# Three fp32r passes for a graph block's context products, with a new order of calls and an earlier first split

## The chip, the cores and the metric

The kernel runs on one core of one Trainium2 chip. The metric is the time on the device in microseconds (us), the median of several runs. TensorE is called PE here, VectorE DVE, ScalarE ACT, GpSimd POOL and SyncE SP.

## The reference, cut to what matters

128 graphs of 128 nodes with 384 features go through two blocks, each followed by a residual addition and a layer norm. The first block is a masked attention with 12 heads. The second, which most of the change touches, has two layers:

```python
for l in range(L):                                   # L = 2
    m_left = einsum('bsh,oh->bso', h, W_left[l]);  m_right = einsum('bsh,oh->bso', h, W_right[l])
    u_left = einsum('bih,bjh->bij', h, m_left) / temper
    u_right = einsum('bih,bjh->bij', h, m_right) / temper
    u = u_left * adj_tri + u_left * diag_mask + u_right * swapaxes(adj_tri, 1, 2)
    delta_exp_u = exp(u) * adj
    attention = delta_exp_u / (sum(delta_exp_u, axis=2, keepdims=True) + 1e-10)
    h_lin = einsum('bsh,oh->bso', h, W_lin[l]) + b_lin[l]
    ctx = matmul(attention, h_lin)
    h = relu(_layer_norm(ctx, ln_a[l], ln_b[l]))
```

Everything is float32.

## The kernel before

Two graphs make a group (`G` = 2, index `b`), so there are 64 groups, and every tile holds both graphs of one group. The work of a group is cut into calls, which are spread over seven stages. One turn of the main loop, called a round here, serves seven groups at once: `ahead` (group i+1), `now` (i), `behind` (i-1), `leaving` (i-2), `last` (i-3), `past` (i-4) and `gone` (i-5). The first rounds and the last ones are unrolled, with the calls whose group does not exist left out.

Each engine has a hand-written list of calls, its `body`, and goes through it in order. The calls tell each other with semaphores that they are done. So the order of the work on an engine is exactly the order of these lines, and a call that waits holds up everything behind it on its engine. The eight PSUM banks are shared by a table, `BANK_TILES`: a PE call first waits (`take`, L997) until the tile that stood in its bank before has been copied out.

The large products are made in fp32r. Each operand is kept as a high part, rounded to fp32r, and a low part, the rest. `split_product` (L973 to L975) makes three matmuls out of one: low times high, high times low, high times high. The high parts are written by ACT (`x1T_high` L619, `h1_high` L658, the weights L580) or DVE (`split_x` L726), the low parts by POOL (`split_x` L507, `x1T_low` L532, `h1_low` L539) or DVE (the weights, L706). Four kinds of products are made on plain fp32 operands: the scores (L1023), the attention times V (L1036, `attend`), u (L1062) and the context (L1081).

For one layer `l` of the second block the calls of a group follow each other like this. `make_n` (3 calls, PE) and `copy_n` (L626, ACT) give the projected features. `make_u` (L1062, PE), `gate_u` (L831) and `add_u` (L837, both DVE) give u, and `exp_gates` (L637, L638, ACT, seven small instructions) its exponential. `weigh` (L843, DVE) multiplies with the adjacency and writes `att`. `make_hlin` (PE) and `copy_hlin` (L849, DVE) give h_lin for each graph. `context` (L1081) makes one fp32 matmul of 386 columns for each graph, 384 features and 2 columns of ones that give the row sum. `sum_rows` (L855, L860, DVE), `make_z` (L646, ACT) and `z_stats` (L865, L868, DVE), `std1_power` (L512, POOL) and `make_y` (L885, DVE) normalize. For layer 0, y is turned and goes through DRAM (`turn_y`, `park_y`, `fetch_y`), and `h1_high`, `relu_h1` (L665, ACT) and `h1_low` make the input of layer 1. For layer 1, `affine` (L549, L551, POOL), `add_x1` (L896, DVE), `norm2` and `result` finish.

The first block's part is: `split_x`, `make_qk` (3 calls of 18 matmuls), `copy_qk` (L594, L596), `make_v`, `copy_v` (L745), `scores`, `bias_scores` (L756, 3 calls for each graph), `exp_scores` (L606), `turn_probs` (L767), `park_probs` and `fetch_probs` (L383, L387, through DRAM), `attend`, `turn_o` (L774), `scale_o` (L780, L784), `add_x` (L793), `norm0`, `make_x1` (L815), `turn_x1` (L823). `make_bias` (L733, L736) builds the mask from the adjacency.

At the start SP and ACT load nine weights into tiles that are free then, ACT makes the high parts and DVE the low parts. `w_low(0, CHUNKS_QK)` stands ahead of DVE's first body. POOL sets its constants, then waits for `consts_loaded`, which counts three loads of constants that SP issues behind all weights, and only then starts its first body.

## Time and profile before

| | |
|---|---|
| time, median of 3 runs (lowest, highest) | 2534.44 us (2534.28 to 2536.55) |
| time of the profiled execution | 2537.5 us |
| its span, first to last instruction | 2535.8 us |
| mean granted TensorE clock | 0.992 |
| PE busy | 2461.4 us (97% of the span), 26624 instructions |
| DVE busy | 2034.1 us (80%) |
| ACT busy | 1599.0 us (63%) |
| POOL busy | 891.8 us (35%) |
| DMA | 531.45 MB, mean 210 GB/s |

Busy time is the union of an engine's instructions, so overlapping ones are counted once. Matmuls are pipelined: one begins before the one ahead of it has ended, and what a matmul costs in a row of matmuls is the distance from its start to the next start, not its recorded length. L numbers are lines of the kernel before. A row of waits gives for an engine's instruction what ended the idle time in front of it.

### The profile page before, as it was taken

What the parts mean: (1) busy time and instruction counts of PE and PEld (TensorE: products, weight loads), DVE (VectorE), ACT (ScalarE), POOL (GpSimd) and SP (SyncE); (2) the same over time, 40 slices, a digit from 0 to 9 for tenths busy, and PEclk for the clock granted to TensorE, in tenths of its full rate; (3) what the DMA queues carried; (4) which work ended last, traced back from release to release, by engine and by line L of the source; (5) the groups of instructions that cost most, each with busy time, mean ns of one, the idle gap of its engine ahead of it and who ended that gap; (6) DMA issues with size and microseconds to landing.
All of it is one profiled execution on the core that took longest, in us unless ns stands there. A gap on an engine that the chain in (4) does not pass through costs nothing.

```text
span 2535.8 us, 85263 instructions
## 1 busy us (share of the span) xinstructions
PE 2461.4 (97%) x26624; PEld 2301.1 (91%) x26624; DVE 2034.1 (80%) x7516; ACT 1599.0 (63%) x5532; POOL 891.8 (35%) x1038
## 2 busy tenths in 40 slices
PE   4899999999999999999999999999999999999996
PEld 4799999999999999999999999999999999999985
DVE  4778878878888788788788788788788788788774
ACT  5466567566566566566666666666666666666653
POOL 0133333333333433433433333333333333333333
PEclk9999999999999999999999999999999999999998
DMA  5777677677677777777777777777777777777762
GB/s 177 214 225 217 201 228 216 201 227 215 204 224 216 206 220 215 211 215 217 212 215 216 214 212 215 217 210 217 217 210 214 221 210 211 224 210 208 222 189 71
DMA packets 373447, 531.45 MB, mean 210 GB/s; under 512 B 107408, under 2 KB 299408, under 8 KB 373392
## 3 DMA queue, kind: packets, MB, share of 16 engines
q1 hardware_dynamic: 372528, 529.96, 70.9%
q10 hardware_dynamic: 864, 0.79, 0.1%
q8 instruction: 30, 0.49, 0.1%
q14 instruction: 25, 0.20, 0.0%
HBM read 304.09 MB, written 226.49 MB: 209 GB/s over the span
## 4 chain that ended last, share of the span: by engine, by line
PE 92%; DMA 3%; SPq 1%; DVE 1%; ACT 1%; issue 1%; POOL 1%; POOLq 0%; DVEq 0%; ACTq 0%
PE ps L973 24%; PE ps L975 23%; PE ps L974 23%; PE ps L1062 8%; PE ps L1081 6%; PE ps L1023 4%; PE ps L1036 4%; DMA probsT<-probs_area 1%; SPq L383 1%; DMA o<-o_area 1%; SPq L325 0%; DMA probs_area<-scored 0%; ACT scored L606 0%; DMA ln<-in_ln 0%; DVE scored L767 0%
## 5 line engine op out<-in xcount | busy, mean ns | idle before, releaser
L973 PE MATMUL ps<-hT_hi,w_lo 128*128 128x256 f32 x2304 | 659.0, 286 | 5.4 <-POOL hT_lo L539 5.1
L975 PE MATMUL ps<-hT_hi,w_hi 128*128 128x256 f32 x2304 | 644.6, 280 | 0.0
L974 PE MATMUL ps<-hT_lo,w_hi 128*128 128x256 f32 x2304 | 644.4, 280 | 0.0
L626 ACT ACTIVATE nT<-ps 128x512 f32<-128x512 f32 x384 | 229.9, 599 | 636.9 <-PE ps L975 635.3
L606 ACT ACTIVATE scored<-scored,neg_max 128x128 f32<-128x128 f32 x1536 | 593.9, 389 | 20.0 <-DVE inv_sum L780 15.1
L973 PEld LDWEIGHTS ps<-hT_hi,w_lo 128*128 128x128 f32 x2304 | 432.9, 188 | 23.0 <-issue 6.5
L974 PEld LDWEIGHTS ps<-hT_lo,w_hi 128*128 128x128 f32 x2304 | 434.0, 188 | 0.4
L975 PEld LDWEIGHTS ps<-hT_hi,w_hi 128*128 128x128 f32 x2304 | 433.2, 188 | 0.0
L756 DVE CUSTOM_DVE_ANT_0 scored<-ps,bias 128x128 f32<-128x128 f32 x1536 | 352.8, 285 | 60.5 <-issue 42.3
L973 PE MATMUL ps<-xT_hi,w_lo 128*128 128x256 f32 x1152 | 344.9, 299 | 31.5 <-POOL xT_lo L507 31.5
L975 PE MATMUL ps<-xT_hi,w_hi 128*128 128x256 f32 x1152 | 326.8, 284 | 0.0
L974 PE MATMUL ps<-xT_lo,w_hi 128*128 128x256 f32 x1152 | 326.8, 284 | 0.0
L638 ACT ACTIVATE u<-rolled 32x256 f32<-32x256 f32 (+3 forms) x512 | 164.1, 321 | 215.3 <-DVE rolled L837 215.3
L507 POOL TENSOR_TENSOR xT_lo<-xT_raw,xT_hi 128x768 fp32r<-128x768 f32 x64 | 124.1, 1939 | 497.5 <-DVE xT_hi L726 478.8
L606 ACT ACTIVATION_READ_ACCUMULATOR scored<-scored,neg_max 128x1 f32 x1536 | 288.8, 188 | 0.0
L973 PE MATMUL ps<-w_hi,hT_lo 128*128 128x384 f32 x768 | 277.7, 362 | 0.0
L975 PE MATMUL ps<-w_hi,hT_hi 128*128 128x384 f32 x768 | 258.7, 337 | 0.0
L974 PE MATMUL ps<-w_lo,hT_hi 128*128 128x384 f32 x768 | 258.6, 337 | 0.0
L973 PEld LDWEIGHTS ps<-xT_hi,w_lo 128*128 128x128 f32 x1152 | 219.8, 191 | 40.2 <-issue 23.9
L512 POOL TENSOR_TENSOR rstd<-var,half 128x2 f32<-128x2 f32 x128 | 88.2, 689 | 424.0 <-DVE var L805 390.0
L767 DVE STREAM_TRANSPOSE scored<-scored 128x1536 f32<-128x1536 f32 x128 | 224.2, 1752 | 7.5 <-ACT scored L606 7.2
L974 PEld LDWEIGHTS ps<-xT_lo,w_hi 128*128 128x128 f32 x1152 | 220.0, 191 | 7.9
(97 smaller groups left out, 5575.3 us busy)
## 6 DMA issues: line engine op xcount, KB each, us to landing
probs_area<-scored SPq DMA_DIRECT2D x512, 192.0 KB, 3.1
probsT<-probs_area SPq DMA_DIRECT2D x128, 768.0 KB, 5.2
xT_raw<-in_xT SPq DMA_DIRECT2D x64, 384.0 KB, 5.9
o_area<-turned SPq DMA_DIRECT2D x512, 48.0 KB, 1.7
o<-o_area SPq DMA_DIRECT2D x128, 192.0 KB, 3.1
x_nat<-in_x SPq DMA_DIRECT2D x64, 384.0 KB, 5.9
x1T_area<-turned SPq DMA_DIRECT2D x256, 96.0 KB, 2.6
x1T<-x1T_area SPq DMA_DIRECT2D x64, 384.0 KB, 3.1
```

The lines of the kernel that those rows point to most:

```text
L507: nc.gpsimd.tensor_tensor(xT_lo[:], xT_raw[:], xT_hi[:].bitcast(F32), ALU.subtract) \
L606: last = nc.scalar.activation(scored[:, b, :, n], scored[:, b, :, n], ACT.Exp, bias=neg_max[:, b, n:n + 1], scale=-1.0, accum_out=row_sum[ ...
L626: nc.scalar.activation(nT[:, p].rearrange("p b s n -> p s b n"), ps[tile][:, :].rearrange("p (s b n) -> p s b n", s=2, b=G), ACT.Identity) ...
L638: last = nc.scalar.activation(u[rows, :, a * SQ:N], rolled[rows, :, 0:N - a * SQ], ACT.Exp, scale=TEMPER)
L756: last = nc.vector.tensor_tensor_reduce(out=scored[:, b, :, n], in0=ps[tiles[h]][:, blk * N:(blk + 1) * N].rearrange("p (c q) -> p c q", q ...
L767: nc.vector.transpose(squares, squares).then_inc(probs_turned.sem, 1)
L973: nc.tensor.matmul(out_, a_lo, b_hi, start=start, stop=False)
L974: nc.tensor.matmul(out_, a_hi, b_lo, start=False, stop=False)
L975: return nc.tensor.matmul(out_, a_hi, b_hi, start=False, stop=stop)
L1023: last = nc.tensor.matmul(tiles[h][:, blk * N:(blk + 1) * N], qkT[rows, blk, 0, cols], qkT[rows, blk, 1, cols], start=True, stop=True, til ...
L1062: last = nc.tensor.matmul(tile[a * SQ:(a + 1) * SQ, b * U_COLS:(b + 1) * U_COLS], hT[:, a, b, p], nT[:, p, b].rearrange("p s n -> p (s n)" ...
L1081: nc.tensor.matmul(tile[:, 0:D + ONES], att[:, b], hlin[:, b], start=True, stop=True) \
```

## The change

The change does these things.

- The context is made by `split_product`: three fp32r matmuls of 386 columns in place of one fp32 matmul. For that, `weigh` writes its product back into `u`, ACT copies `u` to `att_hi` (`att_high`, one instruction for both graphs) and each graph's `hlin` to `hlin_hi` (`hlin_high`), DVE writes `att_lo` (`att_low`, for both graphs), and POOL writes `hlin_lo` (`hlin_low`, for each graph).
- h1: `relu_h1` now comes first, on three feature blocks as before. Then `h1_high` copies, and `h1_low` subtracts, for each graph (two instructions each in place of three), and PE waits for the half of the graph that it needs.
- POOL no longer waits for the constants ahead of its first body. `affine` waits for them in the first group, and so does `copy_hlin` on DVE.
- DVE's first `split_x` comes ahead of all low parts of the weights.
- POOL sets `rolled` to zero first, and PE makes 12 fp32 matmuls of 256 columns on these zeros before anything else (`WARM`).
- All five bodies have a new order, and `BANK_TILES` a new table. The contexts of layer 0 stand at the start of the next round. `attend(., 1)` is made in the next round, for `behind`. `make_u` of layer 1 has moved from `last` to `past`, and all of `make_v(., 0)` stands ahead of `attend(now, 0)`. On SP, `fetch_o(behind, 1)` is followed by `load_adj1` and `load_x1`, `load_x` stands ahead of `fetch_probs(now, 0)`, and `keep_x1` stands behind `fetch_probs(now, 1)`.

The core of the diff; of the bodies only PE's is shown, those of DVE, ACT, POOL and SP change in the same manner.

```diff
+WARM = 12
...
-        att = sb("att", [P, G, N])
+        att_hi = sb("att_hi", [P, G, N], F32R)
+        att_lo = sb("att_lo", [P, G, N], F32R)
         hlin = sb("hlin", [P, G, D + ONES])
+        hlin_hi = sb("hlin_hi", [P, G, D + ONES], F32R)
+        hlin_lo = sb("hlin_lo", [P, G, D + ONES], F32R)
...
-        h1T_hi_ready = events("h1T_hi_ready", FB)
+        h1T_hi_ready = events("h1T_hi_ready", G)
         h1T_ready = events("h1T_ready", 1)
-        h1T_split = events("h1T_split", 1)
+        h1T_split = events("h1T_split", G)
...
+            nc.gpsimd.memset(rolled[:], 0.0).then_inc(zeros_set, 1)
+            whole = u[:]
...
-            pool.wait_ge(consts_loaded, 48)
...
+            def hlin_low(g, l, b):
+                pool.wait_ge(hlin_hi_ready[l].sem, g.value(hlin_hi_ready[l], b + 1))
+                nc.gpsimd.tensor_tensor(hlin_lo[:, b], hlin[:, b], hlin_hi[:, b].bitcast(F32), ALU.subtract) \
+                    .then_inc(hlin_split[l].sem, 1)
...
-            def h1_low(g):
-                pool.wait_ge(h1T_ready.sem, g.value(h1T_ready, 1))
-                for f in range(FB):
-                    last = nc.gpsimd.tensor_tensor(
-                        hT_lo[1][:, f].rearrange("p (b a q) -> p a b q", b=G, a=NQ), h1T[:, :, :, f],
-                        hT_hi[1][:, f].rearrange("p (b a q) -> p a b q", b=G, a=NQ).bitcast(F32), ALU.subtract)
-                last.then_inc(h1T_split.sem, 1)
+            def h1_low(g, b):
+                pool.wait_ge(h1T_hi_ready.sem, g.value(h1T_hi_ready, b + 1))
+                cols = slice(b * N, (b + 1) * N)
+                nc.gpsimd.tensor_tensor(hT_lo[1][:, :, cols].rearrange("p f (a q) -> p a f q", q=SQ), h1T[:, :, b],
+                                        hT_hi[1][:, :, cols].rearrange("p f (a q) -> p a f q", q=SQ).bitcast(F32),
+                                        ALU.subtract).then_inc(h1T_split.sem, 1)
...
-                if not g.first:
+                if g.first:
+                    pool.wait_ge(consts_loaded, 48)
+                else:
...
-                wait_layer_before(act, g, l, att_ready, 1)
+                wait_layer_before(act, g, l, att_split, 1)
...
+            def att_high(g, l):
+                act.wait_ge(att_ready[l].sem, g.value(att_ready[l], 1))
+                wait_layer_before(act, g, l, ctx_done, G)
+                nc.scalar.activation(att_hi[:], u[:], ACT.Identity).then_inc(att_hi_ready[l].sem, 1)
+
+            def hlin_high(g, l, b):
+                act.wait_ge(hlin_ready[l].sem, g.value(hlin_ready[l], b + 1))
+                wait_layer_before(act, g, l, ctx_done, b + 1)
+                nc.scalar.activation(hlin_hi[:, b], hlin[:, b], ACT.Identity).then_inc(hlin_hi_ready[l].sem, 1)
...
-            def h1_high(g):
+            def relu_h1(g):
                 act.wait_ge(yT_moved.sem, g.value(yT_moved, 16))
-
                 if g.first:
                     act.wait_ge(consts_loaded, 48)
-                else:
-                    act.wait_ge(u_done[1].sem, g.value(u_done[1], 0))
-                    act.wait_ge(hlin_done[1].sem, g.value(hlin_done[1], 0))
                 for f in range(FB):
-                    nc.scalar.activation(hT_hi[1][:, f].rearrange("p (b a q) -> p a b q", b=G, a=NQ),
-                                         h1T[:, :, :, f], ACT.Relu, bias=ln0[:, 1, f:f + 1],
-                                         scale=ln0[:, 0, f:f + 1]).then_inc(h1T_hi_ready.sem, 1)
-
-            def relu_h1(g):
-                for f in range(FB):
-                    act.wait_ge(h1T_hi_ready.sem, g.value(h1T_hi_ready, f + 1))
                     last = nc.scalar.activation(h1T[:, :, :, f], h1T[:, :, :, f], ACT.Relu,
                                                 bias=ln0[:, 1, f:f + 1], scale=ln0[:, 0, f:f + 1])
                 last.then_inc(h1T_ready.sem, 1)
 
+            def h1_high(g):
+                act.wait_ge(h1T_ready.sem, g.value(h1T_ready, 1))
+
+                if not g.first:
+                    act.wait_ge(u_done[1].sem, g.value(u_done[1], 0))
+                    act.wait_ge(hlin_done[1].sem, g.value(hlin_done[1], 0))
+                for b in range(G):
+                    cols = slice(b * N, (b + 1) * N)
+                    nc.scalar.activation(hT_hi[1][:, :, cols].rearrange("p f (a q) -> p a f q", q=SQ), h1T[:, :, b],
+                                         ACT.Identity).then_inc(h1T_hi_ready.sem, 1)
...
-                    w_low((CHUNKS_QK, CHUNKS1)[part], (CHUNKS1, CHUNKS)[part])
+                    w_low((0, CHUNKS1)[part], (CHUNKS1, CHUNKS)[part])
                     if part == 0:
                         dve.wait_ge(consts0_loaded, 48)
                         nc.vector.tensor_scalar(bqk[:, 0], bqk[:, 0], Q_SCALE, None, ALU.mult).then_inc(bq_scaled, 1)
-                    else:
-                        dve.wait_ge(consts_loaded, 48)
-
-            w_low(0, CHUNKS_QK)
...
-                wait_layer_before(dve, g, l, ctx_done, G)
-                nc.vector.tensor_tensor(att[:], u[:], adj1[l][:], ALU.mult).then_inc(att_ready[l].sem, 1)
+                nc.vector.tensor_tensor(u[:], u[:], adj1[l][:], ALU.mult).then_inc(att_ready[l].sem, 1)
+
+            def att_low(g, l):
+                dve.wait_ge(att_hi_ready[l].sem, g.value(att_hi_ready[l], 1))
+                nc.vector.tensor_tensor(att_lo[:], u[:], att_hi[:].bitcast(F32), ALU.subtract) \
+                    .then_inc(att_split[l].sem, 1)
 
             def copy_hlin(g, l, b):
                 tile, = banks_of("hlin", (l, b))
                 dve.wait_ge(hlin_done[l].sem, g.value(hlin_done[l], b + 1))
-                wait_layer_before(dve, g, l, ctx_done, b + 1)
+                if g.first:
+                    dve.wait_ge(consts_loaded, 48)
+                wait_layer_before(dve, g, l, hlin_split, b + 1)
...
-                pe.wait_ge(att_ready[l].sem, g.value(att_ready[l], 1))
-                pe.wait_ge(hlin_ready[l].sem, g.value(hlin_ready[l], b + 1))
-                nc.tensor.matmul(tile[:, 0:D + ONES], att[:, b], hlin[:, b], start=True, stop=True) \
-                    .then_inc(ctx_done[l].sem, 1)
-
+                pe.wait_ge(att_split[l].sem, g.value(att_split[l], 1))
+                pe.wait_ge(hlin_split[l].sem, g.value(hlin_split[l], b + 1))
+                split_product(tile[:, 0:D + ONES], att_hi[:, b], att_lo[:, b], hlin_hi[:, b], hlin_lo[:, b],
+                              True, True).then_inc(ctx_done[l].sem, 1)
+
+
+            pe.wait_ge(zeros_set, 1)
+            for _ in range(WARM):
+                nc.tensor.matmul(ps[0][:, 0:GN], rolled[:, 0, 0:P], rolled[:].rearrange("p b n -> p (b n)")[:, 0:GN],
+                                 start=True, stop=True)
             pe.wait_ge(pool_consts, 1)
 
             def body(ahead, now, behind, leaving, last, past, gone):
+                if last: context(last, 0, 0)
+                if last: context(last, 0, 1)
+                if past: make_n(past, 1, 2)
+                if past: make_hlin(past, 1, 1)
                 if now: scores(now, 1)
+                if behind: attend(behind, 1)
+                if past: make_u(past, 1)
+                if now: make_v(now, 1)
                 if leaving: make_n(leaving, 0, 0)
-                if past: make_hlin(past, 1, 0)
                 if leaving: make_n(leaving, 0, 1)
                 if leaving: make_n(leaving, 0, 2)
-                if past: make_hlin(past, 1, 1)
+                if leaving: make_hlin(leaving, 0, 0)
                 if ahead: make_qk(ahead, 0)
                 if ahead: make_qk(ahead, 1)
+                if ahead: make_qk(ahead, 2)
                 if past: context(past, 1, 0)
-                if leaving: make_hlin(leaving, 0, 0)
                 if past: context(past, 1, 1)
-                if ahead: make_qk(ahead, 2)
+                if ahead: make_v(ahead, 0)
                 if leaving: make_hlin(leaving, 0, 1)
                 if leaving: make_u(leaving, 0)
                 if now: attend(now, 0)
                 if ahead: scores(ahead, 0)
+                if last: make_hlin(last, 1, 0)
                 if last: make_n(last, 1, 0)
                 if last: make_n(last, 1, 1)
-                if leaving: context(leaving, 0, 0)
-                if leaving: context(leaving, 0, 1)
-                if ahead: make_v(ahead, 0)
-                if last: make_n(last, 1, 2)
-                if ahead: make_v(ahead, 1)
-                if now: attend(now, 1)
-                if last: make_u(last, 1)```

PE, in the main loop, at the two contexts of layer 0. Before they stand behind `make_n(last, 1, 1)` (the 128x256 rows) and ahead of `make_v(ahead, 0)` (the 128x384 rows on xT):

```order
L974 MATMUL ps<-hT_lo,w_hi 128x256
L975 MATMUL ps<-hT_hi,w_hi 128x256
L997 REGISTER_ALU
L1081 MATMUL ps<-hlin,att 128x386 x2
L997 REGISTER_ALU
L973 MATMUL ps<-w_hi,xT_lo 128x384
```

Now they open the round, ahead of `make_n(past, 1, 2)`:

```order
L1013 MATMUL ps<-hlin_hi,att_lo 128x386
L1014 MATMUL ps<-hlin_lo,att_hi 128x386
L1015 MATMUL ps<-hlin_hi,att_hi 128x386
L1037 REGISTER_ALU
L1088 REGISTER_ALU
L1013 MATMUL ps<-hT_hi,w_lo 128x256
```

Two fp32 matmuls have become two times three fp32r ones, and the calls of PE that stand around them are others.

ACT, the end of the round in the change: `hlin_high(leaving, 0, 1)`, `exp_gates(leaving, 0)`, then `copy_n(last, 1, 0)` and `att_high(leaving, 0)`:

```order
L668 ACTIVATE hlin_hi<-hlin 128x386
L650 REGISTER_ALU
L657 ACTIVATE u<-rolled 32x256
L656 ACTIVATE u<-rolled 32x2x32
L657 ACTIVATE u<-rolled 32x2x96
L656 ACTIVATE u<-rolled 32x2x64
L657 ACTIVATE u<-rolled 32x2x64
L656 ACTIVATE u<-rolled 32x2x96
L657 ACTIVATE u<-rolled 32x2x32
L643 REGISTER_ALU
L645 ACTIVATE nT<-ps 128x2x2x128
L663 ACTIVATE att_hi<-u 128x256
```

The last instruction of the round is new and stands behind a copy of PE's next to last call; before, the round ended on ACT with `h1_high`.

DVE, the start of the program, before (`w_low`, then `split_x(0)`):

```order
L706 TENSOR_TENSOR w_lo<-probsT,w_hi 128x384 x6
L726 CAST xT_hi<-xT_raw 128x768
L706 TENSOR_TENSOR w_lo<-probsT,w_hi 128x384 x2
L706 TENSOR_TENSOR w_lo<-turned,w_hi 128x384 x2
L706 TENSOR_TENSOR w_lo<-x1T,w_hi 128x384 x2
L706 TENSOR_TENSOR w_lo<-x_kept,w_hi 128x384 x2
L706 TENSOR_TENSOR w_lo<-nT,w_hi 128x384
L715 TENSOR_SCALAR bqk<-bqk 128x3
L733 TENSOR_SCALAR bias<-adj 128x256
```

and in the change:

```order
L758 CAST xT_hi<-xT_raw 128x768
L741 TENSOR_TENSOR w_lo<-probsT,w_hi 128x384 x8
L741 TENSOR_TENSOR w_lo<-turned,w_hi 128x384 x2
L741 TENSOR_TENSOR w_lo<-x1T,w_hi 128x384 x2
L741 TENSOR_TENSOR w_lo<-x_kept,w_hi 128x384 x2
L741 TENSOR_TENSOR w_lo<-nT,w_hi 128x384
L750 TENSOR_SCALAR bqk<-bqk 128x3
L765 TENSOR_SCALAR bias<-adj 128x256
```

The cast has moved ahead of the low parts; `make_bias` stands where it stood, and the other 12 low parts still follow it.

## Rows read from the trace of the kernel before

**Rows 1.** The page, part 1: busy time of each engine

```profile
PE 2461.4 (97%) x26624; PEld 2301.1 (91%) x26624; DVE 2034.1 (80%) x7516; ACT 1599.0 (63%) x5532; POOL 891.8 (35%) x1038
```

**Rows 2.** Windows: length, then PE, PEld, DVE, ACT, POOL busy, PEclk, DMA share, GB/s

```profile
43.40:48.60 5.20, 5.19 (x24) 5.19 (x25) 1.95 (x17) 2.60 (x12) 0.00 (x0) 0.50 0.73 174
2300.00:2340.00 40.00, 40.00 (x434) 37.59 (x433) 33.27 (x124) 25.62 (x88) 14.21 (x17) 1.00 0.70 205
```

**Rows 3.** Timeline of PE, one same call 51 rounds apart: start, length, instruction

```profile
255.74 0.95 PE L1023 MATMUL ps<-qkT 32*128 32x128 f32 x24
...
2203.26 0.95 PE L1023 MATMUL ps<-qkT 32*128 32x128 f32 x24
```

**Rows 4.** Chain of waits, pieces of the contexts: start, length, what

```profile
2385.27 0.65 PE ps L1081 x2
...
2399.58 1.30 PE ps L1081 x4
```

**Rows 5.** Timeline of PE, fp32r matmuls of 384 and 256 columns, a `make_u`

```profile
1202.32 0.34 PE L975 MATMUL ps<-w_hi,hT_hi 128*128 128x384 f32 x1
...
1203.37 0.33 PE L975 MATMUL ps<-w_hi,hT_hi 128*128 128x384 f32 x1
...
1211.51 0.28 PE L974 MATMUL ps<-hT_lo,w_hi 128*128 128x256 f32 x1
...
1215.63 1.46 PE L1081 MATMUL ps<-hlin,att 128*128 128x386 f32 x4
...
1222.98 1.81 PE L1062 MATMUL ps<-nT,h1T 128*32 128x160 f32 x48
1224.73 0.95 PE L1023 MATMUL ps<-qkT 32*128 32x128 f32 x24
```

**Rows 6.** Groups: count, busy us, mean ns of one, idle before

```profile
L843 DVE TENSOR_TENSOR att<-u,adj 128x256 f32<-128x256 f32 x128 | 54.3, 424 | 8.6 <-ACT u L638 8.5
...
L619 ACT ACTIVATE hT_hi<-x1T 128x384 fp32r<-128x384 f32 x128 | 66.3, 519 | 9.0 <-DMA x1T<-x1T_area 7.4
...
L532 POOL TENSOR_TENSOR hT_lo<-x1T,hT_hi 128x384 fp32r<-128x384 f32 x128 | 130.1, 1017 | 65.8 <-ACT hT_hi L619 65.8
```

**Rows 7.** Timeline of ACT in the steady part

```profile
1215.83 0.60 ACT L626 ACTIVATE nT<-ps 128x512 f32<-128x512 f32 x1 [1.52 <-PE ps L975]
...
1232.22 0.40 ACT L638 ACTIVATE u<-rolled 32x256 f32<-32x256 f32 x1
...
1234.19 0.60 ACT L626 ACTIVATE nT<-ps 128x512 f32<-128x512 f32 x1
```

**Rows 8.** Timeline of DVE in the steady part, `turn_o(behind, 1)` to the end of `bias_scores(now, 1, 2)`

```profile
1223.32 0.58 DVE L774 STREAM_TRANSPOSE turned<-ps 128x384 f32<-128x384 f32 x1
...
1238.21 0.55 DVE L849 TENSOR_TENSOR hlin<-ps,blin 128x384 f32<-128x384 f32 x1
```

**Rows 9.** Timeline of POOL, PE and DVE at the start of the program

```profile
22.02 1.80 POOL L507 TENSOR_TENSOR xT_lo<-xT_raw,xT_hi 128x768 fp32r<-128x768 f32 x1 [18.73 <-DMA ln<-in_ln]
...
23.97 0.55 PE L973 MATMUL ps<-xT_hi,w_lo 128*128 128x256 f32 x1 [23.97 <-POOL xT_lo L507]
...
7.46 2.90 DVE L706 TENSOR_TENSOR w_lo<-probsT,w_hi 128x384 fp32r<-128x384 f32 x6 [7.46 <-ACT w_hi L580]
...
22.29 1.69 DVE L733 TENSOR_SCALAR bias<-adj 128x256 f32<-128x256 f32 x1 [6.47 <-DMA adj<-in_adj]
24.01 0.49 DVE L736 SCALAR_TENSOR_TENSOR bias<-adj,beta,bias 128x256 f32<-128x256 f32 x1
...
36.17 0.28 DVE L756 CUSTOM_DVE_ANT_0 scored<-ps,bias 128x128 f32<-128x128 f32 x1
```

**Rows 10.** Timeline of POOL and DVE near the end of the program

```profile
2527.14 0.99 POOL L549 TENSOR_TENSOR res<-y,ln 128x384 f32<-128x384 f32 x1
2527.29 1.26 DVE L896 SCALAR_TENSOR_TENSOR res<-res,x_kept 128x384 f32<-128x384 f32 x1 [2.02 <-POOL res L551]
...
2529.43 0.56 DVE L896 SCALAR_TENSOR_TENSOR res<-res,x_kept 128x384 f32<-128x384 f32 x1 [0.88 <-POOL res L551]
```

131 lines of the change are left out of this document (73 added, 58 removed).

## The prediction

> **What bounds the kernel now.** I read the busy times first: PE is busy for 2461.4 of 2535.8 us, the next engine, DVE, for 2034.1 [rows 1]. Then the windows, to see whether PE's share is an average over different stages. In a window of 40 us near the end of the steady part PE is busy for 40.00 of 40.00 us at granted clock 1.00, and DVE for 33.27, ACT for 25.62, POOL for 14.21 [rows 2]. So in the loop PE never waits, and a round takes exactly as long as PE's own list. The same call 51 rounds apart stands at 255.74 and 2203.26 us [rows 3], which gives (2203.26 - 255.74) / 51 = 38.19 us for a round. The idle 2535.8 - 2461.4 = 74.4 us of PE lie at the two ends. A change can win in two places: in PE's own work, at full value, 64 times, and in the ends. It can lose everything in a third, by a wait of PE in the round: 1 us there costs some 55 us.
>
> **The contexts on PE.** In the chain of waits one context costs 0.65 us, the four of a round 2.60 [rows 4]. An fp32r matmul of 384 columns follows the one ahead of it after (1203.37 - 1202.32) / 6 = 0.175 us [rows 5]; 386 columns are the same. Three of them are 0.525 us. The weight loads of 128 columns lie beside the matmuls in both forms. The gain is 0.65 - 0.525 = 0.125 us for a context, and 256 contexts give **-32.0 us**.
> The Trainium skill (TensorE: Matmul & The Clock Gate, "Back-to-back issue gap") gives N / 2.4 + 2.5 ns, an estimate of 163 ns for 386 columns, by which the gain would be 256 x 0.16 = 41 us. The row decides: here a matmul of 384 columns takes 175 ns.
>
> **The new work beside PE.** For each group ACT gets two `att_high` and four `hlin_high`, at most 0.52 us each [rows 6], less the two instructions that h1 saves: some +2 us on 25.6 in 40. DVE gets two `att_low` at 0.42 [rows 6]: +0.8 on 33.3 in 40. POOL gets four `hlin_low` at 1.02 [rows 6]: +4.1 on 14.2 in 40. None of the sums comes near the new round of 38.19 - 0.50 = 37.7 us. What counts are the four places where PE's new list comes close behind another engine. I placed the calls after each other with the durations of before; `make_n` and `make_qk` cost 18 x (1215.63 - 1211.51) / 35 = 2.12 us, `make_hlin` 9 x 0.175 = 1.57, `make_v` the same and 0.1 for the change of form, `make_u` 1224.73 - 1222.98 = 1.75 [rows 5]. A copy by ACT starts 0.20 us after PE has gone on to its next call (1215.63 to 1215.83) [rows 5, 7].
> - End of the round: `make_n(last, 1, 0)` ends, then copy 0.2 + 0.5, `att_high` 0.5, `att_low` 0.42 and some 0.1 for the semaphores, 1.7 us, while PE makes `make_n(last, 1, 1)` for 2.12. Slack 0.4 before the context.
> - `make_qk(ahead, 0)` takes the bank of `make_n(leaving, 0, 2)`. ACT copies the call before (0.2 + 0.5), then runs `exp_gates` for 1234.19 - 1232.22 = 1.97 [rows 7], then the copy, 0.6: 3.3 us, against 2.12 + 1.57 = 3.69 on PE. Slack 0.4.
> - `make_qk(ahead, 2)` takes a bank of the scores and waits for `bias_scores(now, 1, 2)`. On DVE the same calls from `turn_o(behind, 1)` on take 1238.21 - 1223.32 = 14.9 us before [rows 8]. The new list leaves out two `add_x1`, one `copy_v`, one `copy_hlin` (0.48 each, the spacing of six 384-column subtractions, 2.90 / 6 [rows 9]) and puts in `make_y`, 1.4 (my estimate, two instructions of that width and two small ones): 14.4. On PE `make_u`, `make_v`, three `make_n`, `make_hlin` and two `make_qk` stand in between, 1.75 + 1.67 + 6.36 + 1.57 + 4.24 = 15.6. Slack 1.1.
> - `scores(ahead, 0)` waits for `copy_hlin(leaving, 0, 1)`: slack 0.6 by the same placing.
> The other waits have over 1 us. So I cost them all at **0**, and what hides them is those few tenths. `hlin_low` is hidden by two or more calls of PE everywhere.
>
> **The start.** PE's first matmul waited for POOL, and POOL for the constants until 22.02 us [rows 9]. That wait goes. x was there before 10.3 us, since the cast did not wait for it. So xT_lo is ready near 9 us, and PE starts when six low parts of the weights are, at 7.46 + 2.90 = 10.4 us, not at 23.97 [rows 9]: 13.6 us earlier. What is late next is the mask. DVE's `make_bias` waited for the adjacency until 22.29 [rows 9], a load that SP still issues behind all the weights. After it come 12 more low parts, 12 x 0.48 = 5.8 us. So the first `bias_scores` moves from 36.17 [rows 9] only to 22.3 + 0.8 + 5.8 + 0.5 (`copy_v`) = 29.4 us. Of these 6.8 us about 1.6 are lost again, because `split_x(1)` waits on DVE for `make_v(0, 1)`, which now follows `scores(0, 1)` on a PE that has stood still. In a stretch after a wait of 3.4 us the granted clock was 0.50, 1.2 instead of 2.4 GHz [rows 2]. From there to the steady part the rounds wait for the attention's way through DRAM. Placing the calls by hand with the durations of before gives two more terms. The new order lets `scores(2, 1)` run in front of `attend(1, 1)` instead of behind it, +1.7, but the first context now waits at the head of its round for the split, -1.9. Together **-5 us**; bounds 0 (the DRAM way ends as before) and -11 (all 6.8 and more kept). The 12 matmuls on zeros end before 10.4 us and cost nothing; since PE then waits for DVE's mask anyway, I give the warm clock nothing either.
>
> **The end.** In the last rounds there is no `make_qk` to hide chains. The last context of layer 0 comes one `make_hlin` later, +1.6. The chains of `exp_gates` and the split stick out of the shorter rounds by 1 to 2 us in three of them, where before similar waits stood, net +1. The last chain (u, gate, exp, product, then high, low) is longer by 0.9, h1 by halves gives back about 1.5. **+2 us**, bounds -2 and +7.
>
> **Sum.** -32 - 5 + 2 = -35 us. The profiled execution took 2537.5 us (span 2535.8), so it would take 2502.5; it lies 3.1 us above the median of 2534.4, from which I count: **2499.4 us**. With the bounds of the ends this case alone reaches from 2492 to 2509.
>
> **The rivals.** A measurement of this kernel tells 0.2% (5 us) from no change.
> - **The low parts get in DVE's way, a little.** Near the end of the trace an `add_x1` that started 0.15 us behind a POOL instruction took 1.26 us, the same one without it 0.56 [rows 10]: DVE stood still until POOL was done. So a DVE instruction with two inputs in SBUF can lose up to 0.7 us to one of POOL. The Trainium skill (SBUF — State Buffer, "Who interferes with whom") says just that, of two SBUF inputs on DVE against a read by GpSimd; the trace agrees. POOL gets 4.1 us more per round, and `att_low`, with two inputs in SBUF and 0.4 us of slack, stands where `affine` runs. If it is held once by 0.7, PE waits 0.3 us in each of 55 rounds: +16, 2516 us. For it speaks how near the two stand; against it, that most DVE instructions have one input in PSUM or only one.
> - **Slower: DVE becomes the clock of the round.** The chain from `turn_o` to `bias_scores(now, 1, 2)` holds `add_x`, `result`, the cast, `weigh` and a second `add_x`, and in front of it two `add_x1` and `scale_o`. If four of them are held by 0.7, it ends 2.8 us later, PE waits 2.8 - 1.1 = 1.7 us a round, and 55 x 1.7 - 35 = +58: 2592 us. It decides from 1.1 us on, and from 1.1 + 35 / 55 = 1.7 us on the kernel is slower. Against it: DVE is idle for 7 of 40 us [rows 2], and the steady rows of before show no such loss.
> - **The waits eat just the gain** (0.55 to 0.75 us a round): 2529 to 2540 us.
> - **The new start brings nothing**, since the mask is late: 2504. That is inside the range of the forecast and has no chance of its own.
>
> **How the numbers follow.** The forecast has 0.58, the small waits (2509 to 2529) 0.25, the case of no change 0.06, slower 0.11. Faster by over 0.2% is 0.58 + 0.25 = 0.83, the same 0.06, slower 0.11. The range takes the forecast's own bounds and most of the small waits: 2491 to 2526 us.
>
> **What would show it.** Right: PE busy 40.00 of 40.00 us in a steady window, a round of 37.7 us, contexts of 3 x 0.175 us, the first matmul on x near 10.4 us, the first `bias_scores` near 29.4, DVE's wait for the adjacency still there. Wrong: any wait of PE that comes back 50 times or more. On `att_lo` it is the end of the round, on `neg_max` the chain on DVE, on `nT` the copy behind `exp_gates`. `add_x` or `att_low` longer than their medians in most rounds would show the hold by POOL, and a spacing of the new matmuls other than 0.175 would move the largest term.

## The result and the profile after

The changed kernel takes **2558.31 us** (median of 4 runs, 2556.21 to 2559.66) against 2534.62 before: a ratio of 1.0089, 95% interval 1.0076 to 1.0102. It is slower by 24 us. I had forecast 2499.4 us.

Page of the changed kernel, busy time of each engine (answers to [rows 1]), and then the windows (answers to [rows 2]):

```profile
PE 2460.6 (96%) x26904; PEld 2353.2 (92%) x26904; DVE 2238.8 (88%) x7644; ACT 1730.8 (68%) x5852; POOL 1187.2 (46%) x1231
```

```profile
core 0: us, PE busy (x) PEld busy (x) DVE busy (x) ACT busy (x) POOL busy (x), PEclk, DMA share, GB/s
1200.00:1240.00 40.00, 39.75 (x435) 38.23 (x435) 36.57 (x128) 28.64 (x98) 20.20 (x21) 1.00 0.73 221
2300.00:2340.00 40.00, 39.75 (x488) 38.08 (x484) 36.52 (x124) 28.30 (x98) 20.46 (x21) 1.00 0.70 205
```

PE is no longer busy for 40.00 of 40.00 us. DVE grew by 204.8 us (2034.1 to 2238.8), of which the new `att_low` are 64.9. The contexts themselves came out as forecast: in the timeline of PE their six matmuls start 0.175 us apart.

```profile
1209.42 0.34 PE L1013 MATMUL ps<-hlin_hi,att_lo 128*128 128x386 f32 x1
1209.59 0.34 PE L1014 MATMUL ps<-hlin_lo,att_hi 128*128 128x386 f32 x1
1209.77 0.34 PE L1015 MATMUL ps<-hlin_hi,att_hi 128*128 128x386 f32 x1
...
1210.46 0.34 PE L1013 MATMUL ps<-w_hi,xT_lo 128*128 128x384 f32 x1
```

To see where the time went I cut both executions at the same two calls, `make_u(g, 0)` of group 4 and of group 60, 56 rounds apart. Chain of waits of before, and then of after (start, length, what):

```profile
253.39 1.77 PE ps L1062 x48
...
2391.84 1.77 PE ps L1062 x48
```

```profile
256.62 1.77 PE ps L1102 x48
...
2400.68 1.77 PE ps L1102 x48
```

The three parts of each span (2535.8 before, 2556.0 after); the line "forecast" is the sum of the prediction, its 4 us for the contexts outside the 56 rounds shared between the ends:

| | to group 4 | a round, 56 times | from group 60 to the end |
|---|---|---|---|
| before | 253.4 | 38.19 | 144.0 |
| forecast | -7 | 37.69 (-28) | 0 |
| after | 256.6 (+3.2) | 38.29 (+5.6) | 155.3 (+11.4) |

The sum is +20.2 us of span. Against the forecast the start is 10 us off, the rounds 34, the end 11.

What PE waits for in the steady part, the waits from 300 to 2300 us, first of its matmuls, then of its weight loads (total, times, longest):

```profile
PE ps L1013 <- DVE neg_max L788: 13.2, 52, 0.3
PE ps L1013 <- DVE att_lo L878: 2.9, 10, 0.3
```

```profile
PEld ps L1013 <- DVE neg_max L788: 23.8, 52, 0.5
```

The 52 waits for `neg_max` are `make_qk(ahead, 2)`, which waits for `bias_scores(now, 1, 2)`: once in each round. The view lists less than is lost, since a matmul's recorded length covers part of the gap behind it: the one at 1245.33 us, with 0.26 us listed, starts 0.53 us after the one ahead of it, where 0.12 is usual. DVE's groups, first of before and then of after (busy us, mean ns of one):

```profile
L896 DVE SCALAR_TENSOR_TENSOR res<-res,x_kept 128x384 f32<-128x384 f32 x128 | 69.8, 547 | 5.9 <-POOL res L551 5.9
L914 DVE TENSOR_SCALAR res<-res,mv,rstd 128x384 f32<-128x384 f32 x128 | 55.3, 471 | 1.1 <-POOL rstd L512 0.8
L837 DVE TENSOR_TENSOR rolled<-rolled 128x64 f32<-128x64 f32 x128 | 26.0, 203 | 2.3
```

```profile
L874 DVE TENSOR_TENSOR u<-u,adj 128x256 f32<-128x256 f32 x128 | 113.1, 884 | 5.8 <-ACT u L657 5.8
L952 DVE TENSOR_SCALAR res<-res,mv,rstd 128x384 f32<-128x384 f32 x128 | 104.2, 854 | 1.3 <-POOL rstd L520 1.0
L934 DVE SCALAR_TENSOR_TENSOR res<-res,x_kept 128x384 f32<-128x384 f32 x128 | 103.1, 805 | 6.8 <-POOL res L565 5.3
L869 DVE TENSOR_TENSOR rolled<-rolled 128x64 f32<-128x64 f32 x128 | 66.9, 523 | 2.3
```

The same `weigh` took 424 ns before [rows 6] and takes 884, `result` went from 471 to 854, `add_x1` from 547 to 805, `add_u` from 203 to 523. What runs beside them shows in the timelines of DVE and then of POOL in one round:

```profile
1216.14 0.86 DVE L869 TENSOR_TENSOR rolled<-rolled 128x64 f32<-128x64 f32 x1
...
1235.89 0.22 DVE L869 TENSOR_TENSOR rolled<-rolled 128x64 f32<-128x64 f32 x1
1237.72 1.67 DVE L952 TENSOR_SCALAR res<-res,mv,rstd 128x384 f32<-128x384 f32 x2
1240.95 1.25 DVE L874 TENSOR_TENSOR u<-u,adj 128x256 f32<-128x256 f32 x1
```

```profile
1215.92 1.00 POOL L539 TENSOR_TENSOR hlin_lo<-hlin,hlin_hi 128x386 fp32r<-128x386 f32 x1 [0.35 <-ACT hlin_hi L668]
...
1236.22 1.86 POOL L515 TENSOR_TENSOR xT_lo<-xT_raw,xT_hi 128x768 fp32r<-128x768 f32 x1 [1.32 <-DVE xT_hi L758]
1238.04 1.14 POOL L539 TENSOR_TENSOR hlin_lo<-hlin,hlin_hi 128x386 fp32r<-128x386 f32 x1
...
1240.81 1.11 POOL L539 TENSOR_TENSOR hlin_lo<-hlin,hlin_hi 128x386 fp32r<-128x386 f32 x1 [1.09 <-ACT hlin_hi L668]
```

Each long one on DVE shown here starts within a `hlin_low` or runs into one, and ends 0.1 to 0.3 us after it; the `add_u` of 1235.89, with POOL idle, takes 0.22. This is [rows 10] again, in every round. Not every long one is held by `hlin_low`: the long `add_x1` (1.24 us from 1224.64) stands beside `x1T_low` (POOL, 1.03 us from 1224.44), which the new order has put there.

What it does to the list that `make_qk(ahead, 2)` waits for can be read off directly. On DVE, from `turn_o(behind, 1)` to the end of `bias_scores(now, 1, 2)`, first and last instruction:

```profile
1229.58 0.58 DVE L806 STREAM_TRANSPOSE turned<-ps 128x384 f32<-128x384 f32 x1
...
1244.98 0.29 DVE L788 CUSTOM_DVE_ANT_0 scored<-ps,bias 128x128 f32<-128x128 f32 x1
```

With the last read of the accumulator this is 15.69 us, in each of the 52 rounds from 300 to 2300 us to within 0.02. The kernel before took 14.97, and the prediction had 14.4.

The rounds of the changed kernel come in two lengths, 44 of about 38.15 us and 12 of 38.7 or more. The long ones are those in which PE waits for `att_lo` too. They differ from the short ones in `weigh(leaving, 0)`, which starts 0.14 us behind a POOL instruction of `affine` in both. One pair of a short round, and then a pair as in the long rounds (shown from run e3 below, where nearly all are of this kind), each first DVE and then POOL:

```profile
1219.84 0.42 DVE L874 TENSOR_TENSOR u<-u,adj 128x256 f32<-128x256 f32 x1
1219.70 1.44 POOL L563 TENSOR_TENSOR res<-y,ln 128x384 f32<-128x384 f32 x1 [2.36 <-DVE y L923]
```

```profile
1217.87 1.24 DVE L874 TENSOR_TENSOR u<-u,adj 128x256 f32<-128x256 f32 x1
1217.72 1.11 POOL L563 TENSOR_TENSOR res<-y,ln 128x384 f32<-128x384 f32 x1 [2.36 <-DVE y L923]
```

In the 44 short rounds DVE takes 0.42 us and POOL 1.44; in 11 of the 12 long ones DVE takes 1.24 and POOL 1.11, then `att_low` takes 0.90 beside the next `affine`, and PE waits 0.29 us for it. So the hold can fall on either engine, and it costs PE something only when it falls on DVE.

### The profile page after: what moved, and what is told of

The parts are those of the page before. It is cut to its first block, busy times and chain, and to the rows that moved or that the text cites. A ratio compares the mean times of both kernels' runs of the same rounds, so it can differ in the third digit from the quotient of the medians.

```text
span 2556.0 us, 87333 instructions
## 1 busy us (share of the span) xinstructions
PE 2460.6 (96%) x26904; PEld 2353.2 (92%) x26904; DVE 2238.8 (88%) x7644; ACT 1730.8 (68%) x5852; POOL 1187.2 (46%) x1231
## 4 chain that ended last, share of the span: by engine, by line
PE 47%; DVE 36%; issue 11%; DMA 2%; DVEq 2%; SPq 1%; POOL 0%; ACT 0%; POOLq 0%; ACTq 0%
PE ps L1013 14%; PE ps L1014 12%; PE ps L1015 12%; DVE scored L788 6%; PE ps L1102 5%; DVE scored L799 4%; DVE res L952 3%; DVE u L874 3%; PE ps L1063 2%; DVE y L923 2%; PE ps L1076 2%; DVE res L825 2%; DVE turned L806 2%; DVE y L928 1%; DVE res L816 1%
## 5 line engine op out<-in xcount | busy, mean ns | idle before, releaser
L1015 PE MATMUL ps<-hT_hi,w_hi 128*128 128x256 f32 x2304 | 643.2, 279 | 0.0
L1014 PE MATMUL ps<-hT_lo,w_hi 128*128 128x256 f32 x2304 | 643.0, 279 | 0.0
L1013 PE MATMUL ps<-hT_hi,w_lo 128*128 128x256 f32 x2304 | 642.7, 279 | 0.0
L645 ACT ACTIVATE nT<-ps 128x512 f32<-128x512 f32 x384 | 230.2, 599 | 472.2 <-PE ps L1015 470.8
L539 POOL TENSOR_TENSOR hlin_lo<-hlin,hlin_hi 128x386 fp32r<-128x386 f32 x256 | 272.3, 1064 | 403.3 <-ACT hlin_hi L668 403.2
L1014 PEld LDWEIGHTS ps<-hT_lo,w_hi 128*128 128x128 f32 x2304 | 433.1, 188 | 0.0
L1013 PEld LDWEIGHTS ps<-hT_hi,w_lo 128*128 128x128 f32 x2304 | 432.6, 188 | 0.5 <-issue 0.5
L1015 PEld LDWEIGHTS ps<-hT_hi,w_hi 128*128 128x128 f32 x2304 | 432.2, 188 | 0.0
L788 DVE CUSTOM_DVE_ANT_0 scored<-ps,bias 128x128 f32<-128x128 f32 x1536 | 352.3, 285 | 20.4 <-issue 14.3
L1013 PE MATMUL ps<-xT_hi,w_lo 128*128 128x256 f32 x1152 | 333.8, 290 | 21.1 <-DVE neg_max L788 14.4
L1014 PE MATMUL ps<-xT_lo,w_hi 128*128 128x256 f32 x1152 | 328.2, 285 | 0.0
L1015 PE MATMUL ps<-xT_hi,w_hi 128*128 128x256 f32 x1152 | 325.7, 283 | 0.0
L520 POOL TENSOR_TENSOR rstd<-var,half 128x2 f32<-128x2 f32 x128 | 88.3, 690 | 413.2 <-DVE var L947 278.9
L1013 PE MATMUL ps<-w_hi,hT_lo 128*128 128x384 f32 x768 | 265.7, 346 | 3.3 <-POOL hT_lo L552 3.1
L1015 PE MATMUL ps<-w_hi,hT_hi 128*128 128x384 f32 x768 | 259.4, 338 | 0.0
L1014 PE MATMUL ps<-w_lo,hT_hi 128*128 128x384 f32 x768 | 259.1, 337 | 0.0
L1013 PEld LDWEIGHTS ps<-xT_hi,w_lo 128*128 128x128 f32 x1152 | 218.5, 190 | 34.0 <-DVE neg_max L788 25.9
L799 DVE STREAM_TRANSPOSE scored<-scored 128x1536 f32<-128x1536 f32 x128 | 224.7, 1756 | 9.9 <-ACT scored L625 9.9
L563 POOL TENSOR_TENSOR res<-y,ln 128x384 f32<-128x384 f32 x128 | 160.1, 1251 | 143.3 <-DVE y L923 143.3
L657 ACT ACTIVATE u<-rolled 32x256 f32<-32x256 f32 (+3 forms) x512 | 164.0, 320 | 83.7 <-DVE rolled L869 83.4
```

Source lines behind the costliest of these rows:

```text
L520: nc.gpsimd.tensor_tensor(out_, in_, half[:, which], ALU.pow).then_inc(ready.sem, 1)
L539: nc.gpsimd.tensor_tensor(hlin_lo[:, b], hlin[:, b], hlin_hi[:, b].bitcast(F32), ALU.subtract) \
L563: nc.gpsimd.tensor_tensor(res1[:, b], y[:, b], ln1[:, 0], ALU.mult).then_inc(y_scaled.sem, 1)
L645: nc.scalar.activation(nT[:, p].rearrange("p b s n -> p s b n"), ps[tile][:, :].rearrange("p (s b n) -> p s b n", s=2, b=G), ACT.Identity) ...
L657: last = nc.scalar.activation(u[rows, :, a * SQ:N], rolled[rows, :, 0:N - a * SQ], ACT.Exp, scale=TEMPER)
L788: last = nc.vector.tensor_tensor_reduce(out=scored[:, b, :, n], in0=ps[tiles[h]][:, blk * N:(blk + 1) * N].rearrange("p (c q) -> p c q", q ...
```

## Experiments

Each run is taken apart at the same two calls. The ratio is to the kernel before, on the same chip.

| run | time, us | ratio, 95% | to group 4 | round | end |
|---|---|---|---|---|---|
| e1 no hlin_low | 2520.4 | 0.992 to 0.995 | 257.0 | 37.69 | 151.0 |
| e2 memset | 2525.8 | 0.995 to 0.997 | 256.2 | 37.80 | 151.4 |
| e3 result late | 2557.4 | 1.007 to 1.010 | 255.4 | 38.26 | 156.3 |
| e4 order only | 2547.6 | 1.003 to 1.006 | 254.2 | 38.21 | 150.8 |
| e5 fix | 2525.6 | 0.995 to 0.997 | 253.9 | 37.70 | 157.4 |
| e6 before, early | 2529.5 | 0.996 to 0.998 | 245.0 | 38.19 | 143.3 |
| e7 late start | 2585.3 | 1.018 to 1.021 | 262.3 | 38.61 | 156.1 |
| e8 fix, start | 2526.0 | 0.995 to 0.998 | 255.7 | 37.69 | 157.3 |
| e9 v first | 2573.1 | 1.013 to 1.016 | 254.8 | 38.59 | 157.3 |
| e10 hlin_high first | 2571.6 | 1.013 to 1.016 | 254.3 | 38.54 | 155.6 |
| e11 old order | 2515.7 | 0.991 to 0.994 | 244.2 | 37.74 | 154.5 |
| e12 its end | 2515.7 | 0.990 to 0.993 | 245.5 | 37.73 | 155.4 |
| e13 v before scores | 2518.8 | 0.991 to 0.995 | 249.4 | 37.69 | 157.2 |
| **e14 plain end** | **2508.1** | 0.987 to 0.990 | 246.8 | 37.74 | 146.0 |

### e1 and e2: is it POOL?

```diff
-                if past: hlin_low(past, 1, 0)      # and the three others
```


> Leaves out the low part of hlin (hlin_lo is set to zero once and stays zero; the third matmul still runs on it), all else as in the changed kernel. Theory A: the in-order chain on DVE from sum_rows to bias_scores(now,1,2) is what sets the round, and it got longer because POOL's subtractions hold DVE instructions with two inputs in SBUF. Then DVE's busy time falls from 2239 to about 2100 us, `weigh` from 884 to about 450 ns, the round from 38.29 to 37.7 us, and the time by 56 x 0.59 = 33 us, to about 2525 us. Theory B: DVE's list is long by its new order and POOL has no part in it. Then DVE's busy time stays above 2210, the round at 38.2 or more, and the time at 2550 us or more.

2520.4 us, the round 37.69: theory A. DVE's busy time is 2142.4, 96 us less, and PE has no wait at all between 300 and 2300 us. `weigh` still takes 804 ns, since it meets `affine` in the new order; `add_u` (225) and `result` (533) are short again. `add_x1` stays at 794: the new order alone, without `hlin_low`, lengthens these two. The list from `turn_o(behind, 1)` to `bias_scores(now, 1, 2)` takes 14.20 us, 1.5 less than in the changed kernel; what is shorter in it is `result` (0.96 for two, from 1.67) and `weigh(past, 1)` (0.42, from 1.25). It also starts when PE lets it: `turn_o(behind, 1)` waits 0.17 us for PE in a round of e1 (at 1215.12 us), and in the changed kernel (at 1229.58 us) it does not wait, since DVE is still busy with what stands in front of it.

```diff
-                nc.gpsimd.tensor_tensor(hlin_lo[:, b], hlin[:, b], hlin_hi[:, b].bitcast(F32), ALU.subtract) \
...
+                nc.gpsimd.tensor_tensor(junk[:, 0:G], half[:, 0], half[:, 1], ALU.mult)
+                nc.gpsimd.memset(junk[:, G:], 0.0).then_inc(hlin_split[l].sem, 1)
```


> As the run without hlin_low, but POOL writes a scratch tile in its place, for some 0.8 us each time and with the contexts waiting for it: POOL is as busy but reads almost nothing. If it is POOL's reading of SBUF that holds DVE (theory A, the form the Trainium skill tells of), DVE is as short as without hlin_low and the time is 2525 to 2532 us. If any work of POOL on SBUF holds DVE, or if the contexts wait for POOL's latency and not for DVE, it is 2550 us or more.

2525.8 us, the time of theory A. But DVE is not as short as without `hlin_low`, as it was expected to be: its busy time is 2182.8, 40 us above e1, and 36 of them are `result` (815 ns, from 533). Timelines of DVE and then of POOL in this run show what a POOL instruction that only writes does:

```profile
1203.79 0.23 DVE L876 TENSOR_TENSOR rolled<-rolled 128x64 f32<-128x64 f32 x1
...
1225.46 1.58 DVE L959 TENSOR_SCALAR res<-res,mv,rstd 128x384 f32<-128x384 f32 x2
```

```profile
1203.68 0.82 POOL L547 MEMSET junk<- 128x862 f32 x1
...
1226.02 0.81 POOL L547 MEMSET junk<- 128x862 f32 x1
```

`add_u`, with two inputs in SBUF, runs through a memset in 0.23 us. So does the `weigh` of 128x256 that stands beside one, in 0.42 us, 56 times. The two `result` instructions, with one SBUF input each, take 1.58 instead of the 0.96 of e1, and end 0.21 us after the memset. So there are two kinds of hold: an instruction with two SBUF inputs is held by POOL's reads, a TENSOR_SCALAR from SBUF to SBUF by its writes too. The Trainium skill (SBUF — State Buffer, "Who interferes with whom") lists both, the second for the modes that take both port pairs, which tensor_scalar can enter; both agree with these rows. Whether `result` ran in such a mode no run shows: one of its instructions takes 0.47 us for 384 columns in the kernel before, on average. In the prediction I had used only the first.

### e3 and e4: the order of the calls

```diff
-                if gone: result(gone)
                 if now: bias_scores(now, 1, 1)
...
                 if now: bias_scores(now, 1, 2)
+                if gone: result(gone)
```


> The changed kernel with one call moved: result(gone), two instructions of 0.85 us on DVE, from in front of bias_scores(now,1,1) to behind bias_scores(now,1,2). Theory A: the chain ahead of qk(ahead,2) is 1.7 us shorter against a wait of some 0.5 to 0.6 us, PE's wait on neg_max goes from 52 times to nearly none, the round becomes 37.7 to 37.9 us and the time 2525 to 2538 us. Rival C: the wait only changes its name (att_lo at the round's end, since all that stands behind it on DVE is late too), the round stays above 38.1 us and the time above 2550.

2557.4 us: no gain, though the wait for `neg_max` is gone. Rival C holds. The waits of PE from 300 to 2300 us have one line left:

```profile
PE ps L1013 <- DVE att_lo L878: 14.2, 53, 0.3
```

At the end of the round the same list of DVE is late again: `add_u` held by `hlin_low` (0.84 us), `weigh` (1.24) and `att_low` (0.90) by `affine`. I had taken the first wait for the only one.

e4 keeps the order and the start of the change, but its contexts are one fp32 matmul on copies that ACT makes, `att_low` and `hlin_low` left out.

> The changed kernel's order, start and h1 halves, but contexts of one fp32 matmul each as before, on unrounded copies that ACT still makes; no low parts of att and hlin. PE's own list is 38.19 us a round again. Theory A: the round is 38.19 (PE never waits), the start as in the changed kernel (+3 us against before), so the time is that of before plus 3 plus what the new order costs at the end: 2538 to 2545 us. Rival D: the new order itself is the loss, whatever the contexts are: round above 38.5 us, 2560 us or more.

2547.6 us. The round is 38.21, PE never waits: as theory A says. But the time is 2.6 us above my bound, and what is lost lies at the end (150.8 against 144.0). That is not the new order alone: `att_high` and `hlin_high` are still made, and each of the five waits for a context ends 0.1 us after an `att_high` of 0.4 us. In the end of this run PE waits 12.5 us for contexts in those five places; before, 4.3 us in two. The two longest, 5.98 and 3.84 us, come from the order: in the last two rounds `context(past, 1, 0)` follows `make_u(past, 1)` directly, where before both `make_hlin(past, 1, .)` stood between them. So up to some 2 of the 7 us (my estimate, five times 0.4) are the copies', and no run separates them from the order's.

### e5: the round repaired

```diff
                 if now: bias_scores(now, 1, 2)
+                if gone: result(gone)                # DVE, moved as in e3
...
                 if last: att_low(last, 0)
+                if past: copy_hlin(past, 1, 0)       # DVE, was ahead of att_low
...
                 if leaving: x1T_low(leaving, 0)
+                if gone: affine(gone, 1)             # POOL, was the first call
```


> Complete computation. The changed kernel with three calls moved: result(gone) behind bias_scores(now,1,2) on DVE (as in the run before), affine(gone,1) on POOL behind x1T_low(leaving,0), copy_hlin(·,1,0) on DVE behind att_low(·,0). Run 3 showed 53 waits for att_lo, with att_low held to 0.90 us by affine and add_u to 0.84 by hlin_low. Theory A (all that is lost in the round is these holds in the DVE chain): the end of the round is earlier by 0.48 (no hold) and 0.25 (no copy_hlin in front), against a loss of 0.57 us a round; the round is 37.7 to 37.85 us and the time 2523 to 2533 us, below before. Rival: the hold moves to add_x1 and the wait to a third place; the round stays above 38.1, the time above 2548.

2525.6 us, round 37.70: theory A. With everything computed, three moved calls bring the round to what the prediction had. The holds themselves have not gone: `add_u` still takes 508 ns and `add_x1` 818. What has changed is the list in front of `bias_scores(now, 1, 2)`, 13.47 us instead of 15.69, and `att_low`, 433 ns instead of 507. What is left of the loss lies at the ends.

### e6 to e8: the start

```diff
-            pool.wait_ge(consts_loaded, 48)      # e6: taken out of the kernel before; e7: put back into the changed one
```


> The kernel before with one edit of the change: POOL waits for the constants where affine first uses them, so PE's first matmul on x no longer waits for them. If the early start is worth what I forecast for it (-5 us), the time is 2531 us. Rival: the way of the first groups through DRAM and the in-order lists swallow the lead, since nothing behind the first rounds gets earlier: within 2 us of before.

> The changed kernel with the start of before: POOL waits for the constants again, and no matmuls on zeros. If the early start gains 5 us inside the changed kernel and the new order loses 8 there, this is slower than the changed kernel by 5 us: 2563 us. If the early start is swallowed, it is the same, 2557 to 2560 us.

e6: 2529.5 us, 7 us faster than before, the start 8.4 shorter. e7: 2585.3 us, its span 24.3 us longer than that of the changed kernel, of which 5.7 are the start. The rest is the round, 38.61 against 38.29: the same calls, but PE now waits 41 times for `att_lo` besides the 51 for `neg_max`. These are the two kinds of rounds of the changed kernel in other shares: 44 of the 56 are long here instead of 12, and in all 44 `weigh(leaving, 0)` is held for 1.24 us. Both kinds start it 0.14 us behind `affine` (but for the first of the 56 rounds), so this trace does not say what decides between them.

e8 loads the first adjacency ahead of the weights and puts the last twelve low parts behind the first `bias_scores`.

> Complete computation. Run e5 with two more edits at the start: the first adjacency is loaded ahead of the weights that SP issues, and the last 12 low parts of the weights come behind the first bias_scores instead of in front. The first bias_scores then starts at about 22 us (when the first scores end) instead of 28.7. If the attention chain from there sets the start, the time is 5 to 7 us below e5. If the lead is swallowed by the first rounds, it is within 2 us of e5.

2526.0 us: no gain. `scores(0, 1)` moved from 31.7 to 27.0 us, but the first `attend` from 49.6 to 51.6; I did not follow why.

### e9, e10 and e13: what the order costs at the start

```diff
+                if now: make_v(now, 1)               # e9
                 if behind: attend(behind, 1)
                 if past: make_u(past, 1)
-                if now: make_v(now, 1)
```


> Complete computation. Run e5 with one call of PE moved: make_v(now,1) in front of attend(behind,1) instead of behind it. In the changed kernel's second and third rounds attend(behind,1) waits for the way through DRAM, make_v(now,1) stands behind it, DVE's split_x(ahead) waits for make_v, and turn_probs(now,0), which starts the next way through DRAM, stands behind split_x (62.90 to 63.25 us; 59.6 us in e6). Theory F: this chain is what the new order costs at the start; freed, the third u is 4 to 8 us earlier and the time 2518 to 2522 us. Rival: the start is bound by SP's queue and the DMAs' length, and the time stays within 2 us of e5 (2525.6).

2573.1 us, a miss: the start did not move and the round went to 38.59. `attend(behind, 1)` now stands behind a call of 1.6 us, and with it `turn_o(behind, 1)`, where DVE's list up to `bias_scores(now, 1, 2)` begins; PE waits for `neg_max` 52 times again. And `make_v` still stood behind `scores(now, 1)`, which waits for its banks.

> Complete computation. Run e9 with hlin_high(past,1,1) in front of exp_gates(past,1) on ACT. In the last round of the changed kernel POOL's last hlin_low (2537.92 to 2538.92 us) holds the last att_low for 1.28 us and the last two contexts wait for both. If it is done while ACT makes the exponentials, the end is 0.8 to 1.5 us shorter, with nothing changed in the steady rounds: 1 us below e9. If it then holds add_u or weigh instead, the time is that of e9 or up to 10 us above (0.2 us in each round).

e10 (`hlin_high(past, 1, 1)` in front of `exp_gates(past, 1)`): 2571.6 us, 1.5 below e9 with overlapping intervals. Its round and end are both a little shorter; it says nothing alone.

```diff
+                if now and not gone: make_v(now, 1)
                 if now: scores(now, 1)
...
-                if now: make_v(now, 1)
+                if now and gone: make_v(now, 1)
```


> Complete computation. Run e5 with make_v(now,1) on PE in front of scores(now,1) in the rounds before the first group leaves (steps 0 to 4), as before behind it in all others. In e5 scores(0,1) waits for its banks until 31.7 us, make_v(0,1) follows at cold clock until 36.5, DVE's split_x(1) waits for it until 36.68, and turn_probs(0,0) stands behind split_x (37.16 us against 34.54 in e11). Theory F2: this is what the new order costs at the start. Then turn_probs(0,0) starts near 34.7, u of group 4 at 246 to 250 instead of 253.9, and the time is 2518 to 2522 us. Rival: another in-order list (SP's) binds; then within 2 us of 2525.6.

2518.8 us, the start 4.5 shorter than in e5: theory F2. Timeline of DVE in e5, and then in e13:

```profile
36.68 0.56 DVE L758 CAST xT_hi<-xT_raw 128x768 fp32r<-128x768 f32 x1 [2.32 <-PE ps L1015]
37.16 1.77 DVE L799 STREAM_TRANSPOSE scored<-scored 128x1536 f32<-128x1536 f32 x1
```

```profile
34.21 0.55 DVE L758 CAST xT_hi<-xT_raw 128x768 fp32r<-128x768 f32 x1
34.68 1.77 DVE L799 STREAM_TRANSPOSE scored<-scored 128x1536 f32<-128x1536 f32 x1
```

`turn_probs(0, 0)` no longer stands behind a cast that waits for a `make_v` on a PE at half clock (granted clock 0.50 from 31.7 to 36.5 us in e5). This explains 4.5 of the 9.7 us between e5 and e11 (below).

Where the other 5.2 lie can be read from the same traces. u of group 0 starts 1.9 us later than in e11 (102.9 against 101.0), u of group 1 6.6 (135.7 against 129.1), though PE makes the same calls in between. In e11 it waits once there, 2.75 us ahead of the first contexts, and the clock stays at 1.00. In e13 it waits 3.02 us ahead of them and, after these six matmuls, 1.15 us more:

```profile
111.75 0.66 PE L1013 MATMUL ps<-w_hi,xT_lo 128*128 128x384 f32 x1 [1.15 <-ACT z L675]
112.21 0.52 PE L1014 MATMUL ps<-w_lo,xT_hi 128*128 128x384 f32 x1
```

From 112 to 118 us the granted clock is then 0.50, and matmuls of 384 columns follow each other after 0.32 us instead of 0.175. PE is busy for 28.6 us of this stretch instead of 25.3. No run takes this second gap away.

### e11, e12 and e14: the old order with the new contexts

e11 is the kernel before with its own order and banks, e6's early start, and the split calls put in: `att_low(leaving, 0)` behind `weigh`, `att_low(past, 1)` behind `bias_scores(now, 1, 2)`, all four `hlin_low` ahead of `affine`.

> Complete computation. The kernel before with its own order of calls, the early start of e6, and the contexts in three fp32r passes; att_high, att_low, hlin_high, hlin_low put in where their inputs are made (POOL's four hlin_low ahead of affine). Theory G (start and end are lost by the new order, the round by the holds): start and end as in e6 and in the kernel before, less 1 us for their contexts, the round between 37.7 us (2499 us) and 38.3 (holds and the split's chain of about 1 us in front of context(leaving,0,0) not covered: 2535 us). Rival: the splits cost the same 20 us at start and end under any order: 2520 us at best.

2515.7 us: start as in e6, round 37.74. But the end is 154.5, not 143.3. The waits of PE from 2357 us on:

```profile
PE ps L1012 <- POOL hlin_lo L537: 11.5, 5, 4.4
PE ps L1012 <- POOL hT_lo L550: 2.7, 1, 2.7
...
PE ps L1012 <- DVE att_lo L879: 1.8, 1, 1.8
```

e12 (in the last rounds `copy_hlin` and `hlin_high` earlier) tried to take away the first of these lines.

> Complete computation. Run e11 with, in the last rounds alone (no group enters any more), copy_hlin(past,1,0) right behind add_u, copy_hlin(past,1,1) right behind weigh, and hlin_high(past,1,0) right behind exp_gates instead of behind att_high. In e11's last 155 us PE waits 11.5 us in 5 places for POOL's hlin_low and 1.8 for att_low; the kernel before has none of these. Theory H: the end grew by 10.5 us because the split of hlin stands behind the exponentials in ACT's and DVE's lists and is not hidden once the rounds are short. Then 3 to 6 us come back at the end, rounds and start unchanged: 2510 to 2513 us. Rival: att_high and att_low, which follow weigh in any order, bind as well; then within 1.5 us of 2515.7.

2515.7 us, the rival: in the same stretch PE waits 12.4 us, 5 times, for `att_lo`. The wait only changed its name.

```diff
+        def plain(g, l):
+            return isinstance(g.step, int) and g.index() >= NG - (4 if l else 2)
...
+                if plain(g, l):
+                    nc.tensor.matmul(tile[:, 0:D + ONES], u[:, b], hlin[:, b], start=True, stop=True) \
+                        .then_inc(ctx_done[l].sem, 1)
+                    return
```


> Complete computation. Run e11, but in the last rounds (layer 1 of the last four groups, layer 0 of the last two) the contexts are one fp32 matmul each on u and hlin, with no high and low parts. Theory I: the 10.5 us that the end grew are the chain high, low (and their hand-overs) in front of each context where no other work of PE hides it. Then the end is 144 to 147 us from u of group 60 instead of 154.5 and the time 2505 to 2509 us. Rival: the end grew for another reason (cold clock, POOL's load from the rounds before); then 2512 us or more.

2508.1 us, end 146.0: theory I. Chain of waits of this run:

```profile
246.78 1.77 PE ps L1121 x48
...
2360.41 1.77 PE ps L1121 x48
```

(2360.41 - 246.78) / 56 = 37.74. It is the fastest of all, 1.2% below before: the old order, the early start, fp32r contexts, and fp32 ones where PE has time.

## Why the prediction was wrong, point by point

- **Contexts, -32.0 us: right.** 0.175 us a matmul, and some -28 us in 56 rounds in e1 and e5 (37.69, 37.70 against 38.19). By the formula of the Trainium skill (TensorE: Matmul & The Clock Gate, "Back-to-back issue gap"), which that section gives for an isolated matmul, it would be 163 ns, an estimate; these rows do not agree.
- **The new work costs 0 in the round: wrong, the largest error (34 us).** The step that failed is the slack of 1.1 us before `make_qk(ahead, 2)`. I had added DVE's durations of before and got 14.4 us; the list takes 15.69. Without `hlin_low` it takes 14.20 (e1), so the placing was right and the hold, at 0, was wrong. In the new order `result`, `weigh`, `add_u` and `add_x1` meet POOL and last 0.3 to 0.5 us longer on average; the round is 38.29 - 37.69 = 0.60 us longer than PE's own list. The third rival had this size, "the waits eat just the gain (0.55 to 0.75 us a round)", and I gave it 0.06. The mechanism is the second rival's: POOL holds DVE, DVE's list sets the round. What I wrote against the first rival, that most DVE instructions have one input in PSUM or only one, does not protect TENSOR_SCALAR (e2).
- **The slack of 0.4 at the end of the round** stood right behind: in e3 it is the wait that takes over. The first rival, `att_low` held by `affine`, is there in 12 of the 56 rounds of the changed kernel.
- **Start, -5 us: half right.** The first matmul on x is at 10.32 us (forecast 10.4), the first `bias_scores` at 28.72 (29.4), DVE's wait for the adjacency is there (6.50 us idle before `make_bias`). The early start by itself gives 8.4 us (e6). But the start as a whole is 3.2 us longer than before: the new order, with all that differs from e11 at the start, costs some 10 to 12 there (256.6 or 253.9 against 244.2 in e11). Step that failed: "about 1.6 are lost again" because `split_x(1)` waits for `make_v(0, 1)`. The mechanism was right, its size was not: moving `make_v` gives back 4.5 (e13). Most of the other 5 us lie between u of group 0 and u of group 1, a second wait and then 6 us at half clock, for which the prediction had no term. The 12 matmuls on zeros have no run of their own; in e6 and e11, which lack them, the granted clock from 10 to 20 us is 1.00 too.
- **End, +2 us: wrong, +11.4.** The order with ACT's copies costs 7 (e4), the splits alone 11 (e11 against e6), both together no more than 11 to 14. The steps that failed are the terms for the split's chains: I had put net +1 for three of the shorter rounds and 0.9 for the last chain. In e11 the last rounds, which have no `make_qk` left to cover anything, wait in five places, and e14 takes 8.5 us back by leaving the splits out there.
- **The sum.** 10 at the start, 34 in the rounds, 11 at the end: 55 us between a forecast of -35 and +20 of span.

What stays open: the other half of the order's cost at the start, which is placed but not tested; how the 7 us of e4 at the end divide between the order and ACT's copies; and what decides in a round whether `weigh(leaving, 0)` or `affine` is held, and so whether it lasts 38.15 or 38.7 us.

## What to carry to other kernels

Where one engine is busy for 40 of 40 us, moving calls by a planner's durations is safe only as far as the slacks exceed what instructions gain in length by their neighbours: here the mean of `weigh` grew from 424 to 884 ns beside POOL. Before giving POOL work, list DVE's instructions with two SBUF inputs and its SBUF-to-SBUF tensor_scalars that can fall beside it, and price each at POOL's remaining duration. A split that is free in the middle is not free in the last rounds; the old form can stay there.

## What the hardware showed that I had not expected

- A TENSOR_SCALAR of 384 columns with one SBUF input is held by POOL's MEMSET (1.58 for two instead of 0.96 us), a TENSOR_TENSOR of two SBUF inputs is not (0.23 us for 64 columns, 0.42 for 256).
- The memset takes 0.81 to 0.82 us with and without a neighbour. Between a `weigh` and an `affine` instruction, both with two SBUF inputs, the hold falls on either side: DVE 1.24 and POOL 1.11 us, or DVE 0.42 and POOL 1.44, with the same 0.14 us between their starts.
- Which side is held can repeat for many rounds. With the same calls, 12 rounds of 56 are of the long kind in the changed kernel and 44 in e7, whose start is later, and the mean round is 0.3 us longer.
